# Decoder layer: the norm and low-rank products of the gated attention moved, group by group, between its filling turns; the ends of both attentions without phantom units

## The chip, the cores and the metric

One core of one Trainium2 chip runs the whole program. The metric is the device time of one execution, in microseconds (us). The engines are TensorE (PE in the rows; its weight loads are PEld), VectorE (DVE), ScalarE (ACT), GpSimd (POOL) and SyncE (SP), which issues all DMAs. Each engine works through its own queue in order; semaphores make one wait for another.

## The reference, cut to what matters

The input x has 32 sequences of 64 tokens with 256 channels: 2048 tokens. The layer is

```python
x = x + gated_attention(layernorm(x))
x = x + cross_attention(layernorm(x), ctx)
x = x + experts(layernorm(x))          # 8 experts, the best 2 of each token
```

The gated attention is, for each of 16 heads of 128 channels,

```python
q, k, v, w = (silu(conv4(h @ W)) for W in (Wq, Wk, Wv, Ww))   # h = layernorm(x)
w    = l2norm(w)
g    = log_sigmoid(h @ Wf1 @ Wf2)        # low rank: h @ Wf1 is 128 wide for all heads
beta = sigmoid(h @ Wb)                   # one number for each head and token
# a scan over time with decays g and writes beta*w; softmax over its slots; output o
gate = h @ Wg1 @ Wg2 + bg2
o    = rmsnorm(o) * norm_w * sigmoid(gate)
y    = o @ Wo
```

All is float32; wide products are made of three products of high and low parts.

## The kernel before

**The opening.** x lies in SBUF as x_all, 16 pairs of sequences (PAIRS) of 128 tokens each, in 4 groups (GROUPS) of 512 tokens. `layernorm_block` (lines 98 to 178) issues six loads on one semaphore: the constants, x, Wf1g1, Wb, norm_w and Wo. DVE waits for all six, takes statistics of all 16 pairs (lines 140 and 143), ACT takes a square root (161), DVE inverts it (146) and normalises a group at a time (153), PE turns it (176), ACT keeps it as xT_all (165). `lowrank_block` (181 to 235) then makes, a group at a time, h @ Wf1 and h @ Wg1 (209) and the beta products (212); ACT applies the sigmoid (225) and keeps f1T (226), DVE keeps g1T (232); at the end 16 small transposes (217) turn beta. A third block multiplies Wo by norm_w on DVE (2146) and clears padding on POOL (2150 to 2153). Every block ends with a barrier of all engines.

**The gated attention.** `gsa_block` (from 238) works on 64 units (UNITS), one for each group and head, in a pipeline four units deep (LIVE = 4). A turn, `body(b, ...)`, finishes unit b (turned output, Wo product), does scores and values of b+1, the q and k products, decays and key-query products of b+2, and the v and w products of b+3. Three filling turns, b = -3, -2, -1 with live = 1, 2, 3, come ahead of the loop and leave out what has no unit yet. The loop runs b = 0 to 63 in full, so that its last three turns also work on the phantom units 64, 65 and 66; for these the tensors have padding. In each engine the order of a turn is written out by hand. On PE: `turn_wdec, turn_v (b+1), project_k (b+2), score_product (b+1), project_q (b+2), turn_score (b+1), turn_o (b), gate_product, decays_chan (b+2), project_v (b+3), turn_probs (b+1), project_out (b), project_w (b+3), probs_wdec (b+1), decay_logits (b+3), key_query, sum_w (b+2), outputs (b+1)`. project_* are line 510, turn_wdec is 517, score_product 533, sum_w 619. At the start of each group (`group_start`) PE clears the output banks (633) and POOL splits the inputs of the next group in high and low parts (`split_inputs`, 399 and 401), for the last group those of a phantom one. POOL also splits the weights of unit b+3 (419, 421) and the output of unit b (433, 437). At a group's end DVE adds the output banks to x_all (940). SP loads the weights of the next unit but one as soon as all readers are through.

**The rest.** Semaphores are cleared, `cross_prep_block` (1267) prepares the cross attention: its loads, norm and weight splits. `cross_block` (1414) has 64 units too (16 pairs times 4 groups of 4 heads), the same depth of four, three filling turns and a loop of full turns with phantom units at its end: project_k and project_q (1555, 1563) work on unit b+3, turn_shares (1585) on b+1, project_out (1596) on b. After a pair's last unit DVE adds the output to x (1776) and takes statistics (1779). `experts_block` follows and stores the result; its products of 8 columns with 128x128 stationary tiles are line 1883.

Of the kernel before, what the change touches and what calls it, by code (L numbers as in the profile page):

```python
# [7 lines left out]
F32 = mybir.dt.float32  # L8
# [6 lines left out]
P = 128  # L15
B, T, HID = 32, 64, 256
TOKENS = B * T
CDIM = 128
# [79 lines left out]
def layernorm_block(nc, sems, tag, x_all, xT_all, ident, load=None, prefetch=(), prefetched=None):  # L98


    with ExitStack() as ctx:
        def sb(name, shape, dt=F32):
            return ctx.enter_context(nc.sbuf_tensor(f"{tag}_{name}", shape, dt))

        def sem(name):
            return sems(f"{tag}_{name}")

        stats = sb("stats", [P, PAIRS, 6])
        moments = sb("moments", [P, PAIRS, 2])
        eps = sb("eps", [P, 1])  # L110
        std = sb("std", [P, PAIRS])
        rstd = sb("rstd", [P, PAIRS])
        xn = sb("xn", [P, 2, NP, HID])
        turned = [ctx.enter_context(nc.psum_tensor(f"{tag}_turned{k}", [P, G], F32)) for k in range(2 * KH)]
        loaded = sem("loaded")
        eps_set = sem("eps_set")
        stats_done = sem("stats_done")
        moments_done = sem("moments_done")
        std_done = sem("std_done")
        rstd_done = sem("rstd_done")  # L120
        xn_done = sem("xn_done")
        turned_done = sem("turned_done")
        kept = sem("kept")
        block = ctx.enter_context(nc.Block())

        @block.sync
        def _(sp):
            if load is not None:
                for dst, src in load:
                    sp.dma_start(dst, src).then_inc(loaded, 16)  # L130
            for dst, src in prefetch:
                sp.dma_start(dst, src).then_inc(prefetched, 16)

        @block.vector
        def _(dve):
            dve.memset(eps[:], EPS).then_inc(eps_set, 1)
            if load is not None:
                dve.wait_ge(loaded, 16 * len(load))
            for p in range(PAIRS):
                dve.bn_stats(stats[:, p, :], x_all[:, p, :]).then_inc(stats_done, 1)  # L140
            for p in range(PAIRS):
                dve.wait_ge(stats_done, p + 1)
                last = dve.bn_aggr(moments[:, p, :], stats[:, p, :])
# [2098 lines left out]
```

## Time and profile before

| | us |
|---|---|
| median of 3 runs | 1775.43 (1774.72 to 1776.04) |
| the profiled execution, its own time | 1777.11 |
| its span, first to last instruction | 1775.3 |
| mean granted TensorE clock | 0.976 of full |
| PE busy | 1666.2 (94%) |
| gated attention, first projection to last output product | 75.3 to 1146.5 |
| cross attention, first projection to last product | 1197.9 to 1643.6 |

A row of the timeline has a start, a duration, the engine, the line, the operation, what it writes and reads, how many instructions are merged in it, and in brackets how long the engine was idle before it and who ended that. A granted clock of 1.00 is 2.4 GHz, one of 0.50 is 1.2 GHz.

### The profile page before, as it was taken

What the parts mean: (1) busy time and instruction counts of PE and PEld (TensorE: products, weight loads), DVE (VectorE), ACT (ScalarE), POOL (GpSimd) and SP (SyncE); (2) the same over time, 40 slices, a digit from 0 to 9 for tenths busy, and PEclk for the clock granted to TensorE, in tenths of its full rate; (3) what the DMA queues carried; (4) which work ended last, traced back from release to release, by engine and by line L of the source; (5) the groups of instructions that cost most, each with busy time, mean ns of one, the idle gap of its engine ahead of it and who ended that gap; (6) DMA issues with size and microseconds to landing.
All of it is one profiled execution on the core that took longest, in us unless ns stands there. A gap on an engine that the chain in (4) does not pass through costs nothing. (4 is left out here: it accounts for less than half of the span.)

```text
span 1775.3 us, 42504 instructions
## 1 busy us (share of the span) xinstructions
PE 1666.2 (94%) x15058; PEld 1394.9 (79%) x15058; DVE 1347.5 (76%) x2416; ACT 1225.2 (69%) x4093; POOL 786.1 (44%) x1180
## 2 busy tenths in 40 slices
PE   3699999999999999999999999849999999999898
PEld 1378888888888888888888888737888888888686
DVE  2278888888888888888888888745776776776776
ACT  1278888878888878888878888746666666666210
POOL 0366666666666666666676666531110110110210
PEclk9899999999999999999999999968999999999899
DMA  2011111101111111011101110040000000000000
GB/s 106 31 46 45 40 34 45 45 30 45 45 45 36 39 45 45 30 45 45 45 30 45 45 45 30 31 176 39 1 0 0 0 0 0 0 0 0 9 16 24
DMA packets 16607, 61.14 MB, mean 34 GB/s; under 512 B 2104, under 2 KB 6336, under 8 KB 15552
## 3 DMA queue, kind: packets, MB, share of 16 engines
q1 hardware_dynamic: 16576, 60.75, 10.2%
q8 instruction: 16, 0.26, 0.1%
q14 instruction: 15, 0.12, 0.0%
HBM read 58.65 MB, written 2.10 MB: 34 GB/s over the span
## 5 line engine op out<-in xcount | busy, mean ns | idle before, releaser
L510 PE MATMUL bank<-x_high,w_high 128*128 (+1 forms) x532 | 228.0, 429 | 11.3 <-issue 5.8
L510 PE MATMUL bank<-x_high,w_low 128*128 (+1 forms) x532 | 209.7, 394 | 0.0
L510 PE MATMUL bank<-x_low,w_high 128*128 (+1 forms) x532 | 209.6, 394 | 0.0
L809 DVE SCALAR_TENSOR_TENSOR w_chan<-bank,head_weights,w_chan 128x504 f32<-128x504 f32 (+2 forms) x198 | 144.2, 728 | 42.3 <-ACT w_chan L683 42.2
L421 POOL TENSOR_TENSOR w_low<-head_weights,w_high 128x1024 fp32r<-128x1024 f32 x67 | 160.8, 2400 | 5.4
L809 DVE SCALAR_TENSOR_TENSOR v_chan<-bank,head_weights,v_chan 128x504 f32<-128x504 f32 (+2 forms) x201 | 146.2, 728 | 17.2 <-ACT v_chan L683 14.7
L446 POOL TENSOR_TENSOR wdec<-w_chan,expDneg 128x512 f32<-128x512 f32 x66 | 85.0, 1288 | 161.8 <-ACT w_chan L735 161.8
L809 DVE SCALAR_TENSOR_TENSOR q_chan<-bank,head_weights,q_chan 128x504 f32<-128x504 f32 (+2 forms) x198 | 144.0, 728 | 2.3
L809 DVE SCALAR_TENSOR_TENSOR k_chan<-bank,head_weights,k_chan 128x504 f32<-128x504 f32 (+2 forms) x198 | 143.6, 725 | 2.1 <-ACT k_chan L683 2.1
L683 ACT ACTIVATE q_chan<-bank,head_weights 128x512 f32<-128x512 f32 x66 | 45.4, 687 | 125.5 <-PE bank L510 125.5
L510 PEld LDWEIGHTS bank<-x_high,w_high 128*128 128x128 f32 x532 | 101.3, 190 | 25.7 <-issue 6.7
L510 PEld LDWEIGHTS bank<-x_high,w_low 128*128 128x128 f32 x532 | 100.4, 189 | 23.8
L1677 ACT CAST x_pc_high<-x_bank 128x256 fp32r<-128x256 f32 x65 | 24.2, 373 | 126.4 <-PE x_bank L1614 126.4
L510 PEld LDWEIGHTS bank<-x_low,w_high 128*128 128x128 f32 x532 | 101.6, 191 | 11.8
L1525 POOL COPY x_ctxg<-ctx_all 128x128 f32 (+1 forms) x18 | 5.2, 290 | 233.6 <-PE x_bank L1620 233.6
L561 PEld LDWEIGHTS bank<-cst,gtmp 128*128 128x128 f32 x528 | 69.3, 191 | 31.5 <-issue 31.5
L719 ACT ACTIVATE probs<-bank,nmax 128x128 f32<-128x128 f32 x260 | 92.0, 365 | 0.4
L1722 DVE COPY x_q_chan<-x_bank 128x512 f32<-128x512 f32 x66 | 45.7, 692 | 57.2 <-PE x_bank L1576 56.9
L789 ACT ACT_TABLE_LOAD x66 | 84.7, 1283 | 1.2
L783 ACT ACT_TABLE_LOAD x66 | 84.7, 1283 | 1.2
L437 POOL TENSOR_TENSOR o_low<-o_chan,o_high 128x512 fp32r<-128x512 f32 x64 | 83.2, 1300 | 5.1
L1726 DVE TENSOR_TENSOR x_k_tok<-x_bank,x_rr 128x512 f32<-128x512 f32 x67 | 46.3, 691 | 49.1 <-ACT x_rr L1669 49.1
(257 smaller groups left out, 5598.7 us busy)
## 6 DMA issues: line engine op xcount, KB each, us to landing
head_weights<-in_w_heads SPq DMA_DIRECT2D x67, 648.5 KB, 3.9
x_all<-in_x SPq DMA_DIRECT2D x1, 2048.0 KB, 8.6
Wo<-in_Wo SPq DMA_DIRECT2D x1, 2048.0 KB, 10.4
prep_raw<-in_xWq SPq DMA_DIRECT2D x2, 1024.0 KB, 7.1
prep_Wo<-in_xWo SPq DMA_DIRECT2D x2, 1024.0 KB, 9.9
experts<-in_experts SPq DMA_DIRECT2D x1, 2048.0 KB
out<-x_all SPq DMA_DIRECT2D x16, 128.0 KB, 1.7
prep_raw<-in_xWk SPq DMA_DIRECT2D x1, 1024.0 KB, 8.2
```

The lines of the kernel that those rows point to most:

```text
L421: pool.tensor_tensor(w_low[par][:], hw[par][:, 0:W_F2], w_high[par][:], ALU.subtract).then_inc(S["w_low_s"], 1)
L437: pool.tensor_tensor(o_low[:], o_chan[:], o_high[:], ALU.subtract).then_inc(S["o_low_s"], 1)
L446: pool.tensor_tensor(wdec[par][:], w[par][:], expDneg[:], ALU.mult).then_inc(S["wdec_s"], 1)
L510: last = pe.matmul(bank[:], weights[par][:, cols], inputs[:, turn, kk, :], start=(kk + i == 0), stop=(kk == KH - 1 and i == 2))
L561: last = pe.matmul(pc(bank4, p), pc(gtmp, p), span, start=True, stop=True)
L683: act.activation(dst[:], bank[:], ACT.Copy, scale=weights[:, c:c + 1]).then_inc(S[step], 1)
L719: last = act.activation(pc(probs, p), pc(bank1, p), ACT.Exp, bias=nmax[:, p:p + 1], accum_out=Z[:, p:p + 1])
L783: act.preload_act_table_set("silu_and_others")
L789: act.preload_act_table_set("natural_log_exp_and_others")
L809: dve.scalar_tensor_tensor(out=d3[:, :, shift:T], in0=x3[:, :, 0:T - shift], scalar=weights[:, c:c + 1], in1=d3[:, :, shift:T], op0=ALU.mu ...
L1722: dve.tensor_copy(q[:], bank2[:]).then_inc(S["q_s"], 1)
L1726: dve.tensor_tensor(heads(k_tok), heads(bank0), over(rr[:, 0:QH], P), ALU.mult).then_inc(S["k_tok_s"], 1)
```

## The change

- The three opening blocks are gone; their work is part of `gsa_block`. x comes in four loads, one for each group, each with a semaphore; the loads are x of group 0, constants, weights of head 0, Wf1g1, Wb, x of group 1, weights of head 1, x of groups 2 and 3, norm_w, Wo.
- Ahead of each filling turn, and once more ahead of the loop, every engine runs `before(step)` for step = 0 to 3: low-rank products and betas of group `step`, and norm and transposes of group `step + 1`. Step 0 also norms group 0. The steps use the two output banks as scratch. Step 2 also multiplies Wo by norm_w on DVE.
- Square root and sigmoid are replaced by Ln and Exp of one table; beta is 1/(1 + exp(-z)), computed with tokens on partitions, so that nothing is turned.
- The last group is a loop of its own; its last four turns are written out with `left` = 4, 3, 2, 1, and leave out what would work on a phantom unit. The last group splits no inputs. In it POOL copies f1 by a product with ones. The last eight units of the cross attention are written out in the same way. No tensor is padded; the last two weight loads and their waits are gone.

```diff
-            layernorm_block(nc, sems, "ln1", x_all, xT_all, ident, load=[
-                (cst[:], ins["consts"]), (x_all[:], x_view), (Wf1g1[:], ins["Wf1g1"]), (Wb[:], ins["Wb"]),
-                (norm_w[:], ins["norm_w"]), (Wo[:], ins["Wo"])])
-            lowrank_block(nc, sems, xT_all, f1T, g1T, beta[:, 0:GROUPS], Wf1g1, Wb, ident)
...
+            before(0)
             body(-3, None, 1, live=1)
+            before(1)
             body(-2, None, 0, live=2)
+            before(2)
             body(-1, None, 1, live=3)
-            with eng.Fori(0, GROUPS) as g:
+            before(3)
+            with eng.Fori(0, GROUPS - 1) as g:
...
+            with eng.Fori(GROUPS - 1, GROUPS) as g:
+                if group_start is not None:
+                    group_start(g, last=True)
+                with eng.Fori(0, H // 2 - 2) as j:
+                    for par in range(2):
+                        body(g * H + j * 2 + par, j * 2 + par, par, left=LIVE + 1)
+            g = GROUPS - 1
+            for h in range(H - 4, H):
+                body(g * H + h, h, h % 2, left=min(LIVE, H - h))
...
+            # tensor engine
+            def turn_x(g):
+                pe.wait_ge(xn_s, g + 1)
+                if g >= 1:
+                    pe.wait_ge(g1_kept, g)
+                    pe.wait_ge(beta_exp_s, g)
+                ...
+            def low_rank(g):
+                pe.wait_ge(xT_kept, KH * (g + 1))
+                pe.wait_ge(low_in, 32)
+                for n in range(2):
+                    for kk in range(KH):
+                        last = pe.matmul(scratch[n], Wf1g1[:, kk, n, :], xT_all[:, kk, group_cols(g)], ...)
+                last.then_inc(low_x, 1)
+            def beta_products(g):
+                pe.wait_ge(f1_kept, g + 1)
+                for p in range(NP):
+                    for kk in range(KH):
+                        at = slice(g * G + p * P, g * G + (p + 1) * P)
+                        last = pe.matmul(scratch[0][:, p * H:(p + 1) * H], xT_all[:, kk, at], Wb[:, kk, :], ...)
+                last.then_inc(beta_x, 1)
+            def before(step):
+                if step == 0:
+                    turn_x(0)
+                low_rank(step)
+                beta_products(step)
+                if step + 1 < GROUPS:
+                    turn_x(step + 1)
+                if step == 3:
+                    pe.wait_ge(g1_kept, GROUPS)
+                    pe.wait_ge(beta_exp_s, GROUPS)
...
+            # vector engine
+            def before(step):
+                if step == 0:
+                    statistics(0)
+                    normalise(0)
+                    statistics(1)
+                keep_g1(step)
+                finish_beta(step)            # add 1, reciprocal
+                if step + 1 < GROUPS:
+                    normalise(step + 1)
+                if 1 <= step and step + 2 <= GROUPS - 1:
+                    statistics(step + 2)
+                if step == 0:
+                    statistics(2)
+                if step == 2:
+                    scale_Wo()
...
+            # scalar engine
+            def before(step):
+                if step == 0:
+                    deviation(0)             # Ln, Exp
+                    keep_xT(0)
+                keep_low_f1(step)
+                exp_beta(step)
+                if step + 1 < GROUPS:
+                    deviation(step + 1)
+                    keep_xT(step + 1)
...
+            # GpSimd
+            def before(step):
+                if step == 0:
+                    weights_there(0, 0)
+                    split_weights(0, 0)
+                    pool.wait_ge(xT_kept, KH)
+                    split_inputs(0, 0)
+                    pool.wait_ge(f1_kept, 1)
+                    keep_f1(0, 0)
+                if step == 1:
+                    pool.wait_ge(beta_s, 1)
+                if step == 3:
+                    pool.wait_ge(xT_kept, KH * GROUPS)
+                    pool.wait_ge(f1_kept, GROUPS)
+                    pool.wait_ge(beta_s, GROUPS)
+                    pool.wait_ge(Wo_s, 1)
...
             # body of the tensor engine, and alike on the others
-                project_v(b + 3, other)
-                if live > 2:
+                if left > 3:
+                    project_v(b + 3, other)
+                if live > 2 and left > 1:
                     turn_probs(b + 1, other)
...
             # cross attention
-            with eng.Fori(0, UNITS // (2 * QUADS)) as m:
+            with eng.Fori(0, UNITS // (2 * QUADS) - 1) as m:
                 for u in range(2 * QUADS):
                     body(m * (2 * QUADS) + u, u)
+            for u in range(2 * QUADS):
+                b = UNITS - 2 * QUADS + u
+                body(b, u, left=min(LIVE, UNITS - b))
```

## Rows read from the trace of the kernel before

**Rows 1.** The page: busy time by engine, and one of the costliest groups.

```profile
PE 1666.2 (94%) x15058; PEld 1394.9 (79%) x15058; DVE 1347.5 (76%) x2416; ACT 1225.2 (69%) x4093; POOL 786.1 (44%) x1180
...
L437 POOL TENSOR_TENSOR o_low<-o_chan,o_high 128x512 fp32r<-128x512 f32 x64 | 83.2, 1300 | 5.1
```

**Rows 2.** Stages: length, busy time and instructions by engine, granted clock, DMA.

```profile
0.00:25.30 25.30, 0.00 (x0) 0.00 (x0) 8.11 (x39) 1.59 (x2) 0.20 (x4) 1.00 0.53 186
...
33.00:60.40 27.40, 23.19 (x64) 7.98 (x64) 2.83 (x5) 5.43 (x9) 0.00 (x0) 1.00 0.00 1
60.40:75.30 14.90, 1.02 (x3) 0.18 (x3) 3.59 (x2) 1.28 (x1) 12.20 (x17) 0.60 0.25 90
75.30:80.60 5.30, 5.30 (x13) 4.14 (x14) 1.50 (x3) 0.69 (x1) 3.95 (x4) 0.50 0.00 0
...
109.30:1146.50 1037.20, 1030.44 (x9863) 889.00 (x9861) 882.86 (x1352) 857.36 (x2432) 671.38 (x968) 1.00 0.12 40
```

**Rows 3.** Timeline of the opening, all engines.

```profile
15.49 5.32 DVE L140 BATCH_NORM_STATS2 ln_stats<-x_all 128x6 f32<-128x256 f32 x16 [14.62 <-DMA Wo<-in_Wo]
...
21.96 1.28 ACT L161 ACT_TABLE_LOAD   x1 [21.96 <-DVE ln_moments L143]
...
25.32 4.80 PE L176 MATMUL ln_turned<-cst,ln_xn 128*128 128x128 f32 x24 [25.32 <-DVE ln_xn L153]
27.33 1.07 ACT L165 COPY xT_all<-ln_turned 128x512 f32<-128x512 f32 x2 [3.76 <-PE ln_turned L176]
27.33 1.38 DVE L153 TENSOR_SCALAR ln_xn<-x_all,ln_moments,ln_rstd 128x256 f32<-128x256 f32 x4 [0.78 <-PE ln_turned L176]
...
39.62 3.70 PE L209 MATMUL low<-xT_all,Wf1g 128*128 128x512 f32 x8 [1.14 <-ACT f1T L226]
...
61.26 3.05 DVE L2146 TENSOR_SCALAR Wo<-Wo,norm_w 128x4096 f32<-128x4096 f32 x1 [0.33 <-PEq L183]
...
69.45 2.34 POOL L401 TENSOR_TENSOR x_low<-xT_all,x_high 128x1024 fp32r<-128x1024 f32 x1
```

**Rows 4.** DMA issues: KB each, median us from issue to landing.

```profile
cst<-in_consts SPq DMA_DIRECT2D x1, 224.0 KB, 2.7
```

**Rows 5.** Timeline of PE alone, late: eight small products in the expert stage.

```profile
1677.82 1.84 PE L1883 MATMUL e_small<-gate_w,e_xg 128*128 128x8 f32 x16
```

**Rows 6.** Timeline of PE alone, the filling turns and the first full turn.

```profile
75.29 0.77 PE L510 MATMUL bank<-x_high,w_high 128*128 128x512 f32 x1 [5.79 <-issue]
...
82.83 0.40 PE L510 MATMUL bank<-x_high,w_high 128*128 128x512 f32 x1
...
93.19 0.66 PE L517 MATMUL bank<-cst,wdec 128*128 128x128 f32 x4
...
95.89 1.16 PE L533 MATMUL bank<-qk,wdec_tok 128*128 128x128 f32 x8 [0.21 <-DVE wdec_tok L820]
...
109.27 0.60 PE L517 MATMUL bank<-cst,wdec 128*128 128x128 f32 x4
```

**Rows 7.** Timeline of PE alone around the last group's first turn.

```profile
888.00 0.60 PE L517 MATMUL bank<-cst,wdec 128*128 128x128 f32 x4
...
905.76 0.60 PE L517 MATMUL bank<-cst,wdec 128*128 128x128 f32 x4
```

**Rows 8.** Timeline of the gated attention's end: PE, then DVE.

```profile
1098.24 0.60 PE L517 MATMUL bank<-cst,wdec 128*128 128x128 f32 x4
...
1114.28 0.60 PE L517 MATMUL bank<-cst,wdec 128*128 128x128 f32 x4
...
1145.63 1.27 DVE L940 TENSOR_TENSOR x_all<-x_all,outacc 128x512 f32 x2
```

**Rows 9.** Timeline of the cross attention's end.

```profile
1630.27 0.50 PE L1555 MATMUL x_bank<-Wk_high,x_ctx_high 128*128 128x512 f32 x1
...
1636.90 0.50 PE L1555 MATMUL x_bank<-Wk_high,x_ctx_high 128*128 128x512 f32 x1
...
1645.03 0.41 DVE L1776 TENSOR_TENSOR x_x_new<-x_all,x_outacc 128x256 f32<-128x256 f32 x1
```

More of the change, by code:

```diff
@@ L473, in body @@
                     sum_y(b, par)
[L474 removed]
+                if left > 3:
+                    weights_there(b + 3, other)
                 if live > 3:
                     split_Wo_high(b, par)
[L477 removed]
+                if left > 3:
+                    split_weights(b + 3, other)
                 if live > 3:
[L479 to L480 removed]
+                    split_Wo_low(b, par, left < LIVE)
+                if live > 1 and left > 2:
                     halve_bias(b + 2, par)
@@ L766, in body @@
                     square_o(b, par)
-                if live > 1:
+                if live > 1 and left > 2:
                     exp_logits(b + 2, par)
@@ L771, in body @@
                     norm_o_of(b, par)
-                if live > 1:
+                if live > 1 and left > 2:
                     log_sigmoid(b + 2, par)
@@ L775, in body @@
                     tap_k(b + 2, par)
-                if live > 2:
+                if live > 2 and left > 1:
                     exp_scores(b + 1, other)
-                if live > 1:
+                if live > 1 and left > 2:
                     exp_down(b + 2, par)
                     exp_up(b + 2, par)
-                tap_v(b + 3, other)
-                if live > 1:
+                if left > 3:
+                    tap_v(b + 3, other)
+                if live > 1 and left > 2:
                     act.preload_act_table_set("silu_and_others")
@@ L790, in body @@
                     log_w(b + 2, par)
-                tap_w(b + 3, other)
-                if live > 1:
+                if left > 3:
+                    tap_w(b + 3, other)
+                if live > 1 and left > 2:
                     norm_w_of(b + 2, par)
-            act.preload_act_table_set("natural_log_exp_and_others")
-            run_units(body, act)
+            run_units(body, act, before)
         @block.vector
@@ L916, in body @@
                     gate_o(b, par)
-                if live > 1:
+                if live > 1 and left > 2:
                     conv_k1(b + 2, par)
@@ L1525, in keep_ctx, with body @@
                 pool.tensor_copy(ctxg[buf][:], ctx_all[:, pair, :]).then_inc(pair_ctx_in, 1)
-            def body(b, u, live=LIVE):
+            def body(b, u, live=LIVE, left=LIVE):
                 ahead = u + 3
-                if ahead % QUADS == 0:
+                if ahead % QUADS == 0 and (not isinstance(b, int) or (b + 3) // QUADS + 1 < PAIRS):
                     pair, buf = (b + 3) // QUADS + 1, (ahead // QUADS + 1) % 2
@@ L1632, in body @@
                     project_out(b, quad_of(u))
-                if live > 1:
+                if live > 1 and left > 2:
                     scores(b + 2)
-                if live > 2:
+                if live > 2 and left > 1:
                     late_ctx(b + 1, buf_of(u + 1))
@@ L1697, in body @@
                     keep_early_ctx(b + 1)
-                if live > 1:
+                if live > 1 and left > 2:
                     exp_scores(b + 2)
```

452 lines of the change are left out of this document (206 added, 246 removed).

## The prediction, made before the kernel was run

> **What bounds the kernel now.** I read the page's busy table first, then the stages, then the timeline at the places that the change touches. PE is busy 94% of the span [rows 1], and from the first full turn to the last output product 1030.4 of 1037.2 us at the full clock [rows 2]. A full turn there takes 16.04 us, from 1098.24 to 1114.28 [rows 8], and PE has no gap in it. Inside the loop nothing can be won without taking work from PE. What is left is at the ends. Before the first projection at 75.29 [rows 6] PE does 30 us of work in 75: it has nothing up to 25.3, its low-rank products keep it at 23.2 of 27.4, and from 60.4 to 75.3 it does 1.0 us, while DVE scales Wo, a barrier passes and POOL splits x and weights [rows 2, 3]. The other ends are the last three turns of each attention, in which PE is fully busy, partly for units that do not exist.
>
> The profiled execution has 1777.11 us, a span of 1775.3 and 1.8 around it. The median of the runs is 1775.43. The sum below is a difference; I take it off both.
>
> **The opening, step by step.** The measure is the first turn_wdec of the loop, now at 109.27 [rows 6].
>
> *Data.* DVE starts at 15.49, and what ended its wait is the load of Wo, the last and largest of six [rows 3]. Now it needs only the first quarter of x and, because every engine waits for POOL's constants, the constants, which are second. The constants took 2.7 us from issue to landing at the head of the queue [rows 4]; the first 25.3 us moved 186 GB/s on average [rows 2], which is 4.7 MB mostly within the first 15.5, some 330 GB/s once it ran; a quarter of x, 0.5 MB, then adds 1.6. I let DVE start at 5.6 (4.5 to 8).
>
> [...]
>
> *Norm of group 0.* Statistics of 16 pairs took 21.96 - 15.49 = 6.5 us with their aggregates [rows 3], so four take 1.6. Ln and Exp of 4 numbers a partition: 0.6 with their waits, and no table load in the way, where the square root had one of 1.28. Normalising four pairs takes 1.4 and copying 1.1 [rows 3]. The transposes start at 9.3. In the trace the first eight took from 25.32 to the copy at 27.33, 2.0 us, the other sixteen 2.8 with their waits [rows 3]; so these eight ran at the low clock, though the record shows no change, and I take 1.1 for eight at the full one. xT of group 0 is kept at 12.5.
>
> *One step.* Low-rank products 3.7; f1 copy 0.6; beta products, eight with 128x128 stationary tiles and 16 columns, not in the trace, nearest the eight with 8 columns in 1.84 [rows 5], of which I take 1.7 to the start of the next; Exp 0.35 and DVE's add and reciprocal 0.55 (small operations; 0.6 to 1.2 together); normalise 1.4; transposes 1.1. Together 9.4, and all of it in series, since every one of these waits for the one before, PE idling about 3.0 of it. In step 0 the products also start at the low clock. At 75.3 to 80.6 the clock was at 0.50 [rows 2] and 12 products spaced 0.43 instead of 0.23 cost 2.4 us; I take that as the price of one low stretch. Step 0 ends at 12.5 + 2.4 + 9.4 = 24.3. POOL splits weights and x beside it (3.4 us each: a copy of 1.04 and [rows 3] 2.34), ready at about 16.
>
> *Filling turn -3*: 12 products and 8 small ones at full clock, 3.9. It ends at 28.2. *Step 1*: 37.6. *Turn -2*: its q products wait for the log-sigmoid's exponential, which ACT now starts only after the two copies of step 1, so they start 1.9 later, at 39.5; from there to the next turn took 82.83 to 93.19, 10.4 [rows 6], so 49.9. *Step 2*: 59.3. *Turn -1*: DVE is late by the scaling of Wo, 3.05 [rows 3], queued ahead of this turn: it ends normalising at 58.2, scaling at 61.2, and one convolution and the scaled transpose (0.65 each) put the score product at 62.6. From it to the first full turn took 95.89 to 109.27, 13.4 with the clearing of the output banks [rows 6]: 76.0 without step 3. *Step 3* has no norm and no transposes: 3.7 + 0.6 + 1.7 + 0.35 = 6.35. The first full turn starts at 82.3. Gain 27.0.
>
> PE waits about 3 us three times here. It has lost its clock after the wait from 60.4 [rows 2]; in stage 33 to 60.4, with gaps of about 1.1 us [rows 3], it kept it. A wait of 2.5 to 3 us is between. I charge one more low stretch: gain 24.6, bounds 27.0 and, with all three, 19.8.
>
> **The last group's start.** Its first turn takes 905.76 - 888.00 = 17.76 [rows 7] instead of 16.04, because POOL splits the inputs of a group that does not exist (2.34 and its copy [rows 3]) ahead of what ACT and then PE wait for. That goes: 1.7. The f1 copy made by a product costs POOL 0.7 more a unit, between 0.6 and the 1.3 of a product of that size [rows 1]; POOL waits over 2 us in every turn afterwards for ACT, which hides it.
>
> **The end of the gated attention.** Turn 61 loses v, w and decay-logit products (3.8 us on PE), but its k and q convolutions on DVE and the silus on ACT keep their times: it ends 1.7 earlier, at 1112.6. Turn 62 is then a chain of unit 63's scores: coefficients 0.6, transposed copy 0.6, scores 1.0, unit 62's scaling and the decays 1.2 on DVE, transposes 0.6, maximum 0.6, gate 0.6, POOL's output split 0.65 + 1.30 [rows 1] with waits 2.1, project_out 1.65, values 1.1, mask 0.7, outputs 1.1; the four exponentials of the scores (1.4) lie beside the gate. That is 12.2: 1124.8. Turn 63: squares and norm 2.3, scaling 0.7, transposes 0.5, gate 0.7, POOL 2.0, project_out 1.65: the additions start at 1132.7 instead of 1145.63 [rows 8], 12.9 less. PE idles in pieces of 2 to 4 us, so I charge one low stretch: 10.5 (8 to 12.9).
>
> **The end of the cross attention.** A turn takes 6.63 [rows 9]. Turn 61 ends at 1629.3, 1.0 earlier than now, as it lacks 2.4 us of products but waits for DVE; turn 62 waits for softmax sums of unit 63 (2.4), then transposes 0.6, project_out 1.5, context products and copies 1.8; turn 63 is project_out, 1.6. The addition starts at about 1637.3 instead of 1645.03 [rows 9]: 7.7; with project_out at the low clock once, 6.6 (5 to 7.7).
>
> **Small things.** Seven semaphores more to clear between the attentions; no row shows one clear, and I bound it by nothing and by the shortest instructions shown, 1.84 / 16 = 0.115 [rows 5]: 0 to 0.8, I take 0.3. POOL's padding work at the cross preparation lay beside a load: nothing.
>
> **Sum.** 24.6 + 1.7 + 10.5 + 6.6 - 0.3 = 43.1 less. The profiled execution would be 1734.0, the median 1775.4 - 43.1 = 1732.3; I say 1732.
>
> **Rivals.**
> 1. *The clock is lost at every one of these waits* (p 0.15). Two more low stretches in the opening, one more in each drain: 2 x 2.4 + 2.4 + 1.1 = 8.3 more: 1740.6. For it: three waits of 3 us. Against: the clock survived gaps in 33 to 60.4.
> 2. *The clock is never lost after its first rise* (p 0.15): 2.4 + 2.4 + 1.1 better: 1726.4.
> 3. *The steps do not interleave with the turns* (p 0.07). If PE's serial steps also delay ACT and DVE, because nothing of a turn lies beside a step, each of the three turns pays the 3 us idle of a step once more, and DVE starts at 8 instead of 5.6: some 12 more, 1744.
> 4. *The opening stays at the low clock throughout* (p 0.03). PE has about 47 us of work there (4 steps of 5.4, turns of 4, 10 and 12); at half speed this adds up to 40: 1772, about no change.
> 5. *Slower: the branches of the loops start to cost* (p 0.03). The turns of both attentions stand in loops of two and of eight units: 30 and 7 rounds. The last group is a second copy of the gated turn behind a loop of its own. If its code must be fetched at each round's branch, PE stands at it. From 1.2 us for each of the 37 rounds (43.1 / 37) the gain is gone, at 2 us the time would be 1732 + 74 = 1806. Against it: PE passes every branch now without a gap (1030.4 of 1037.2). The Trainium skill (Runtime: NRT & Kernel Launch, "Instruction fetch mechanics") says that a taken branch to code outside the fetched pages stalls until it is fetched; by it the new copy of the loop would be at risk, and the trace of before shows no such stall at the old one.
>
> **How the numbers follow.** The forecast itself has 0.57, its own range 1728 to 1737. Rivals 1 and 2 reach to 1741 and 1726. The range 1725 to 1743 leaves out rivals 3 (half), 4 and 5, and some of the forecast's own error: about 0.15. What this measurement can tell from no change is 0.2%, 3.6 us: faster 0.96 (forecast, 1, 2, 3 and most of 4), within it 0.01, slower 0.03 (rival 5).
>
> **What would show it.** Right: the first DVE statistics before 8 us; the first loop turn_wdec near 82 to 87; full turns still 16.04 apart; the last group's first turn no longer than the others; the additions after the last unit 32 to 38 us after turn 61 starts, instead of 47.4; no products of units past 63. Wrong: PE's steps longer than 9.4, because the beta products or the small DVE and ACT operations cost more than I say; a granted clock of 0.50 for most of the opening; a gap at a loop's branch; the drains longer because POOL's output split comes later than the chain says.

## The result and the profile after

The changed kernel takes 1743.97 us (median of 4, 1743.16 to 1744.12) beside 1775.45 of the kernel before (1774.72 to 1776.04): ratio 0.9822, 95% interval 0.9805 to 0.9839. It is faster by 31.5 us where 43.1 were forecast; the time lies 12 us over the forecast and 1 us over the upper end of its range. The profiled execution has 1744.12 and a span of 1742.3, 33.0 less than the span before. (The profiled execution of the kernel before was itself 1.7 over its median; so 33.0 between the spans is 31.5 between the medians.)

The page's busy line, which answers to [rows 1]:

```profile
PE 1640.5 (94%) x14763; PEld 1378.0 (79%) x14763; DVE 1319.2 (76%) x2368; ACT 1190.2 (68%) x3987; POOL 766.4 (44%) x1138
```

The timeline of PE at the first full turn [rows 6], the last group's first turn [rows 7] and turn 62, and of DVE at the additions [rows 8]:

```profile
91.43 0.86 PE L491 MATMUL bank<-cst,wdec 128*128 128x128 f32 x4
...
870.73 0.60 PE L491 MATMUL bank<-cst,wdec 128*128 128x128 f32 x4
886.75 0.60 PE L491 MATMUL bank<-cst,wdec 128*128 128x128 f32 x4
...
1093.86 0.60 PE L491 MATMUL bank<-cst,wdec 128*128 128x128 f32 x4
...
1117.42 1.28 DVE L999 TENSOR_TENSOR x_all<-x_all,outacc 128x512 f32<-128x512 f32 x2 [5.10 <-PE outacc L554]
```

The stages of the changed kernel: opening, full turns, gated end from turn 61 (1079.23), preparation, cross turns, its last turns, experts. Columns as in [rows 2].

```profile
0.00:91.43 91.43, 66.10 (x365) 47.52 (x366) 46.73 (x97) 35.08 (x80) 22.88 (x35) 0.89 0.23 81
91.43:1079.23 987.80, 983.28 (x9402) 848.35 (x9401) 841.08 (x1289) 817.06 (x2315) 647.39 (x920) 1.00 0.12 40
1079.23:1117.42 38.19, 26.23 (x232) 22.05 (x230) 18.34 (x29) 16.91 (x65) 13.27 (x26) 0.84 0.00 1
1117.42:1170.63 53.21, 19.74 (x81) 15.64 (x81) 23.68 (x66) 20.28 (x27) 16.07 (x11) 0.63 0.40 145
1170.63:1591.10 420.47, 415.67 (x4028) 339.30 (x4029) 290.80 (x651) 278.73 (x1458) 51.10 (x136) 0.99 0.01 5
1591.10:1610.50 19.40, 14.76 (x136) 11.77 (x132) 7.90 (x21) 5.01 (x15) 0.00 (x0) 0.83 0.00 1
1610.50:1742.30 131.80, 114.71 (x528) 93.33 (x528) 90.71 (x221) 17.13 (x31) 15.69 (x11) 0.93 0.05 17
```

Laid against the same points of before, the 33.0 us come out like this:

| stretch | forecast | measured |
|---|---|---|
| opening, to the first full turn (109.27 to 91.43) | 24.6 | 17.8 |
| the first full turn itself | 0 | -0.5 |
| last group's first turn (17.76 to 16.02) | 1.7 | 1.7 |
| gated end, turn 61 to the additions (47.39 to 38.19) | 10.5 | 9.2 |
| additions to the first turning of ctx (17.53 to 18.45) | -0.3 | -0.9 |
| cross filling turns | 0 | 0.8 |
| cross rounds, 7 times 0.22 | 0 | 1.6 |
| cross end (50.77 to 45.91 from unit 56's output products) | 6.6 | 4.9 |
| experts (130.27 to 131.80) | 0 | -1.5 |
| sum | 43.1 | 33.0 |

So the opening holds 6.8 of the 10 us that are missing. PE's timeline there: in turn the transposes (L442), the low-rank (L450) and beta products (L459) of steps 0 to 3.

```profile
9.96 1.97 PE L442 MATMUL outacc<-cst,xn 128*128 128x128 f32 x8 [3.45 <-DVE xn L827]
13.09 5.39 PE L450 MATMUL outacc<-xT_all,Wf1g 128*128 128x512 f32 x8 [1.16 <-ACT xT_all L668]
19.16 1.96 PE L459 MATMUL outacc<-Wb,xT_all 128*128 128x16 f32 x16 [0.68 <-ACT f1T L672]
26.27 1.97 PE L442 MATMUL outacc<-cst,xn 128*128 128x128 f32 x8 [5.16 <-DVE xn L827]
...
32.68 3.60 PE L450 MATMUL outacc<-xT_all,Wf1g 128*128 128x512 f32 x8
...
41.24 1.97 PE L442 MATMUL outacc<-cst,xn 128*128 128x128 f32 x8 [2.33 <-DVE xn L827]
...
65.38 1.97 PE L442 MATMUL outacc<-cst,xn 128*128 128x128 f32 x8 [2.33 <-DVE xn L827]
...
84.15 3.60 PE L450 MATMUL outacc<-xT_all,Wf1g 128*128 128x512 f32 x8
```

Two things are to be seen. PE waits 5.16 us for the normalisation of group 1, where the forecast had about 2.3 and where the two later ones have it. And all four sets of transposes take 1.97 us, the price at the low clock (it is 1.06 to 1.10 in versions below that hold the clock). DVE and POOL at that first wait, and then the line's 16 instructions together (ns min/median/max, first and last start):

```profile
22.11 4.11 DVE L827 TENSOR_SCALAR xn<-x_all,moments,rstd 128x256 f32<-128x256 f32 x4
22.26 1.06 POOL L321 CAST w_high<-head_weights 128x1024 fp32r<-128x1024 f32 x1 [2.48 <-DVE beta L839]
23.40 2.34 POOL L323 TENSOR_TENSOR w_low<-head_weights,w_high 128x1024 fp32r<-128x1024 f32 x1
```

```profile
L827 DVE TENSOR_SCALAR xn<-x_all,moments,rstd x16: 315/406/2502, 7.8 to 64.9; 128x256 f32<-128x256 f32 x16
```

Four instructions that take 1.38 in [rows 3] and 1.28 for the groups 2 and 3 here took 4.11, and one of them 2502 ns, beside a subtraction of POOL of 2.34 us. POOL is released by beta (it waits for DVE's reciprocal), so its split starts 0.15 us after DVE turns to normalising. The clock, in stretches of the same trace:

```profile
16.60:23.40 6.80, 3.84 (x21) 2.43 (x19) 2.65 (x6) 1.20 (x4) 1.68 (x2) 1.00 0.28 119
23.40:30.20 6.80, 3.93 (x14) 3.45 (x15) 4.41 (x11) 1.07 (x2) 2.54 (x2) 0.50 0.00 0
30.20:40.50 10.30, 8.04 (x40) 5.38 (x38) 4.16 (x9) 2.58 (x6) 0.61 (x1) 1.00 0.00 0
40.50:47.30 6.80, 6.06 (x19) 5.10 (x20) 4.36 (x14) 2.29 (x5) 0.00 (x0) 0.50 0.01 2
47.30:64.40 17.10, 13.44 (x89) 8.98 (x87) 8.55 (x15) 10.69 (x21) 6.67 (x8) 1.00 0.12 39
64.40:71.20 6.80, 5.82 (x22) 5.34 (x23) 5.77 (x8) 2.29 (x5) 0.00 (x0) 0.50 0.01 2
```

The clock is at its lower level from each of the three waits on, and the transposes and the filling turn behind each pay for it.

### The profile page after: what moved, and what is told of

Same layout as the page of the kernel before. It is cut to its first block and busy times, and to the rows that moved or that the text cites. A ratio compares the mean times of both kernels' runs of the same rounds, so it can differ in the third digit from the quotient of the medians.

```text
span 1742.3 us, 41371 instructions
## 1 busy us (share of the span) xinstructions
PE 1640.5 (94%) x14763; PEld 1378.0 (79%) x14763; DVE 1319.2 (76%) x2368; ACT 1190.2 (68%) x3987; POOL 766.4 (44%) x1138
## 5 line engine op out<-in xcount | busy, mean ns | idle before, releaser
L484 PE MATMUL bank<-x_high,w_high 128*128 (+1 forms) x512 | 220.9, 431 | 3.2 <-ACT gtmp L704 3.2
L484 PE MATMUL bank<-x_low,w_high 128*128 (+1 forms) x512 | 203.2, 397 | 0.0
L484 PE MATMUL bank<-x_high,w_low 128*128 (+1 forms) x512 | 202.8, 396 | 0.0
L866 DVE SCALAR_TENSOR_TENSOR w_chan<-bank,head_weights,w_chan 128x504 f32<-128x504 f32 (+2 forms) x192 | 139.8, 728 | 37.8 <-ACT w_chan L693 37.8
L323 POOL TENSOR_TENSOR w_low<-head_weights,w_high 128x1024 fp32r<-128x1024 f32 x64 | 153.9, 2404 | 5.2
L866 DVE SCALAR_TENSOR_TENSOR v_chan<-bank,head_weights,v_chan 128x504 f32<-128x504 f32 (+2 forms) x192 | 139.8, 728 | 5.9 <-ACT v_chan L693 3.5
L866 DVE SCALAR_TENSOR_TENSOR k_chan<-bank,head_weights,k_chan 128x504 f32<-128x504 f32 (+2 forms) x192 | 139.2, 725 | 4.5 <-ACT k_chan L693 4.5
L866 DVE SCALAR_TENSOR_TENSOR q_chan<-bank,head_weights,q_chan 128x504 f32<-128x504 f32 (+2 forms) x192 | 139.6, 727 | 2.3
L1599 POOL COPY x_all<-x_x_new 128x256 f32 (+1 forms) x16 | 10.0, 625 | 167.5 <-DVE x_stats L1843 167.5
```

The lines of the kernel that those rows point to most:

```text
L323: pool.tensor_tensor(w_low[par][:], hw[par][:, 0:W_F2], w_high[par][:], ALU.subtract).then_inc(S["w_low_s"], 1)
L484: last = pe.matmul(bank[:], weights[par][:, cols], inputs[:, turn, kk, :], start=(kk + i == 0), stop=(kk == KH - 1 and i == 2))
L866: dve.scalar_tensor_tensor(out=d3[:, :, shift:T], in0=x3[:, :, 0:T - shift], scalar=weights[:, c:c + 1], in1=d3[:, :, shift:T], op0=ALU.mu ...
```

## The experiments

Theory A: POOL's split slows DVE's normalisation. Theory B: PE's clock, lost at every wait of a step, takes the rest. Rivals: the loads of x and Wo slow DVE; the clock is not on the path; the parts of the change disturb each other. Ratios are to the kernel before on the same chip.

**The changed kernel again.** No edit.

> The changed kernel itself, once more, beside the kernels of this group: its first measurement was 1743.97 (1743.16 to 1744.12). The executions of the variants spread over 2 to 6 us. If the places where the clock falls and rises differ from one execution to the next, the changed kernel spreads as much (some 1739 to 1745) and its low-clock stretches in the opening and the experts lie elsewhere; if not, it comes out at 1743.5 to 1744.5 again.

Measured: 1744.20 (1743.87 to 1746.42), ratio 0.9818 (0.9804 to 0.9831). The median repeats, single executions vary by 2.6. In this trace the normalisation of group 0 took 4.20 instead of 2.10, beside POOL's subtraction, which had started at 9.24 instead of 9.84; the first full turn starts at 93.27 instead of 91.43. How much of the split falls on group 0 differs from one execution to the next; where a version is compared by its trace, both are given below.

**POOL splits later (theory A against the loads).**

```diff
                     weights_there(0, 0)
+                    pool.wait_ge(xn_s, 1)
                     split_weights(0, 0)
...
                     pool.wait_ge(beta_s, 1)
+                    pool.wait_ge(xn_s, 2)
```

> The changed kernel with one edit: GpSimd splits the weights of units 0 and 1 only after VectorE has normalised group 0 and group 1. In the trace of the changed kernel these two normalisations took 2.10 and 4.11 us, the next two 1.28 each, and the two long ones lie beside GpSimd's split. Theory 1 (GpSimd's subtraction slows VectorE): both take 1.3 to 1.4 again, PE's wait ahead of the second transposes falls from 5.16 to about 2.4, the first full turn starts 3 us earlier (88 instead of 91.4), the time is about 1740.5. Rival (the loads of x and Wo that write into the memory at 8 and 22 us slow VectorE): the 4.11 stay, the time stays within 0.5 of 1744. Second rival (the time is set by something else there): the normalisations are short again but the first full turn stays at 91.

Measured: 1739.47 (1737.85 to 1740.35), ratio 0.9788 (0.9775 to 0.9802); first full turn at 87.99. DVE's normalisations and the line's statistics in this version:

```profile
7.90 1.38 DVE L829 TENSOR_SCALAR xn<-x_all,moments,rstd 128x256 f32<-128x256 f32 x4 [0.67 <-ACT rstd L665]
...
21.77 1.28 DVE L829 TENSOR_SCALAR xn<-x_all,moments,rstd 128x256 f32<-128x256 f32 x4
```

```profile
L829 DVE TENSOR_SCALAR xn<-x_all,moments,rstd x16: 315/407/414, 7.9 to 61.5; 128x256 f32<-128x256 f32 x16
```

No instruction is over 414 ns, with the same loads under way. Theory A holds and is worth 3.4 us at the first full turn (5.3 against the second profile).

**POOL's split moved beside another group.**

```diff
                 if step == 1:
-                    pool.wait_ge(beta_s, 1)
+                    pool.wait_ge(beta_s, 2)
```

> The changed kernel with one number changed: GpSimd waits for the beta of group 1, not of group 0, before it splits the weights of unit 1. The split then starts as VectorE turns to normalising group 2. Theory (GpSimd's split slows whatever VectorE normalises beside it): the normalisation of group 1 takes 1.28 instead of 4.11, that of group 2 takes 4.1 instead of 1.28; PE waits 2.33 ahead of the second transposes and 5.2 ahead of the third, and the time stays within 1 us of the changed kernel's. Rival (group 1's normalisation was slow for a cause of its own, such as Wo's load): group 1 stays at 4.1, group 2 at 1.28.

Measured: 1743.80 (1741.19 to 1744.63), ratio 0.9808 (0.9794 to 0.9821). The slow normalisation moved with POOL; first the groups 1 and 2 on DVE, then POOL:

```profile
25.27 1.29 DVE L827 TENSOR_SCALAR xn<-x_all,moments,rstd 128x256 f32<-128x256 f32 x4
40.25 4.53 DVE L827 TENSOR_SCALAR xn<-x_all,moments,rstd 128x256 f32<-128x256 f32 x4
...
41.55 2.34 POOL L323 TENSOR_TENSOR w_low<-head_weights,w_high 128x1024 fp32r<-128x1024 f32 x1
```

That settles the cause: it is POOL's split, not the group, the load or the step.

**Products of zeros in the waits (theory B).**

```diff
                 if step + 1 < GROUPS:
+                    for _ in range(20 if step == 0 else 9):
+                        pe.matmul(bank3[:], zeros[:, 0:P], zeros[:], start=True, stop=True)
                     turn_x(step + 1)
```

> The changed kernel with products of zeros (128x512 bf16 into bank3) on PE ahead of the transposes of groups 1, 2 and 3: 20 in step 0 and 9 in steps 1 and 2, about what fits into the waits of 5.16, 2.33 and 2.33 us. Nothing else changes. Theory (the waits cost PE its clock, and the low clock costs time): the granted clock stays at 1.00 from its first rise until the loop, the transposes take 1.1 instead of 1.97, the twelve products behind each stretch 2.4 less at most; the first full turn starts 5 to 7 us earlier and the time is 1737 to 1739. Rival (the chain over VectorE and ScalarE sets the pace, PE's clock matters little): the clock stays up, the time falls by 1 to 3 us. Second rival (such products do not keep the clock, or they delay the transposes): 1744 to 1746.

Measured: 1740.16 (1735.69 to 1742.13), ratio 0.9787 (0.9773 to 0.9802). The execution profiled had the slow normalisation of group 0 (4.20), as the second profile of the changed kernel; against that one the first full turn is at 89.30 instead of 93.27. Its clock at the three waits, then PE at the first and the third:

```profile
23.00:30.00 7.00, 6.17 (x37) 3.55 (x37) 5.85 (x10) 0.61 (x3) 3.60 (x3) 1.00 0.01 1
...
40.00:47.00 7.00, 6.64 (x27) 4.15 (x25) 5.63 (x17) 2.72 (x8) 0.00 (x0) 0.76 0.00 0
...
64.00:71.00 7.00, 6.45 (x40) 5.02 (x39) 6.99 (x11) 2.29 (x5) 0.00 (x0) 1.00 0.00 0
```

```profile
28.98 1.10 PE L442 MATMUL outacc<-cst,xn 128*128 128x128 f32 x8 [0.83 <-DVE xn L829]
...
33.55 3.60 PE L450 MATMUL outacc<-xT_all,Wf1g 128*128 128x512 f32 x8
...
65.18 1.09 PE L442 MATMUL outacc<-cst,xn 128*128 128x128 f32 x8 [0.38 <-DVE xn L829]
...
81.64 3.60 PE L450 MATMUL outacc<-xT_all,Wf1g 128*128 128x512 f32 x8
```

The clock holds at the first and the third wait and in part at the second. What a low stretch costs is read from the start of the transposes to the next low-rank products:

| behind the wait of | changed kernel | with products of zeros | difference |
|---|---|---|---|
| step 0 (turn -3) | 6.41 | 4.57 | 1.8 |
| step 1 (turn -2) | 15.48 | 13.73 | 1.8 |
| step 2 (turn -1) | 18.77 | 16.46 | 2.3 |

Together 5.9, or 2.0 each, and a little more for the second if the clock had held there in full; 2.4 was charged. The first full turn gains only 4.0 on the second profile, since three losses stand against this: the first low-rank products, ahead of any product of zeros, took 5.97 instead of 5.22; the nine products of zeros of step 1, for a part at the low clock, took 3.37 and put its transposes off by 0.7; step 3 took 0.4 more. Theory B holds: the low stretches lie on PE's path, though the first full turn gained less than the 5 to 7 us expected.

**The normalisation taken out of the chain.** VectorE and ScalarE; PE is not touched.

```diff
+                if step + 1 < GROUPS:
+                    dve.wait_ge(xT_x, step + 1)
+                    normalise(step + 1)
                 keep_g1(step)
                 finish_beta(step)
-                if step + 1 < GROUPS:
-                    normalise(step + 1)
...
+                if step + 1 < GROUPS:
+                    deviation(step + 1)
                 keep_low_f1(step)
                 exp_beta(step)
                 if step + 1 < GROUPS:
-                    deviation(step + 1)
                     keep_xT(step + 1)
```

> The changed kernel with VectorE normalising group step + 1 ahead of keeping g1 and finishing beta of group step (its scale is made by ScalarE ahead of f1), so that PE's transposes wait only for the copies of f1 and g1 and for the exponential of beta. Theory (the price of a step is its chain of waits in series): PE's waits of 5.16, 2.33 and 2.33 us ahead of the transposes fall to 0.5 to 0.9 each, 7 us together, and the clock isn't lost at them, which is worth some more: first full turn at 80 to 84, the time 1733 to 1737. Rival (the clock is lost all the same): only the 7 us, 1737. Second rival (VectorE then runs late for the filling turns, since statistics and normalisation are queued ahead of the convolutions): gain under 4 us, 1740 to 1744.

Measured: 1731.85 (1731.11 to 1733.32), ratio 0.9750 (0.9737 to 0.9764): 12 us under the changed kernel. The first full turn starts at 81.69, 9.7 sooner than in the first profile of the changed kernel and 11.6 sooner than in the second. PE's waits are short, and two of the three sets of transposes run at the full clock:

```profile
23.77 1.07 PE L442 MATMUL outacc<-cst,xn 128*128 128x128 f32 x8 [0.40 <-ACT beta_exp L678]
...
34.94 1.06 PE L442 MATMUL outacc<-cst,xn 128*128 128x128 f32 x8 [0.40 <-ACT beta_exp L678]
...
56.35 1.93 PE L442 MATMUL outacc<-cst,xn 128*128 128x128 f32 x8 [0.84 <-DVE g1T L834]
```

Three of its normalisations still lie beside POOL (4.29, 3.78, 4.59 us), now off PE's path but for the first and the last.

**Two groups ahead, and POOL later.** Group 1 is normalised ahead of the first low-rank products, groups 2 and 3 at the end of steps 0 and 1:

```diff
+                if step + 2 < GROUPS:
+                    statistics(step + 2)
+                    dve.wait_ge(xT_x, step + 2)
+                    normalise(step + 2)
```

> The changed kernel with both edits that helped, taken further: VectorE normalises group 1 ahead of the first low-rank products and groups 2 and 3 at the end of steps 0 and 1, ScalarE makes each scale as early, and GpSimd splits weights or inputs only after VectorE's normalisation of that place is done. The version with the early normalisation alone took 1731.85; in it three normalisations still lay beside GpSimd and took 4.29, 3.78 and 4.59 us. Theory (VectorE is slowed by GpSimd's subtractions only, and PE's chain pays for it): all four take 1.3 to 1.4, the first transposes start at 9.3 instead of 12.2, the wait of 0.84 in step 2 goes to 0.4, the first full turn starts at 78 to 79 instead of 81.7, the time is 1728 to 1729. Rival (GpSimd's splits, now later, set the start of the filling turns' projections): the turns start later by up to 2, the time is 1730 to 1732.

Measured: 1732.91 (1728.59 to 1734.54), ratio 0.9750 (0.9736 to 0.9763). All four normalisations take 1.38 to 1.51 and the first full turn starts at 79.43, 2.3 before the version above, yet the total can't be told from it. Its trace shows where that went: the cross filling turns took 23.7 instead of 22.8, the cross end 0.8 more and the experts 131.8 instead of 130.2. Each of these stages starts or ends at the low clock, and the clock rises at another place in them; what sets that place is not shown.

**Products of zeros beside that order** (eight ahead of the first transposes, four ahead of the low-rank products, two in the short waits).

> The kernel of the two-ahead order with products of zeros on PE: eight before the first transposes, four before the first low-rank products, two in each short wait of steps 0 to 2. It asks what the clock is still worth in the opening. If the low clock of the first products is what costs (low-rank products of 5.4 us instead of 3.6, transposes 1.97 instead of 1.1): 2 to 3 us less than the two-ahead order, 1725 to 1727. If the chain's other steps set the pace: within 0.5 of it. If products of zeros do not raise the clock or delay the real ones: equal or 1 us more.

Measured: 1731.14 (1729.09 to 1731.65), ratio 0.9740 (0.9726 to 0.9753), first full turn at 78.15: 1.3 earlier. The intervals of the totals overlap; once the waits are short, the products of zeros are worth 1.3 us at the first full turn.

**The ends alone, behind the old opening.** The three old blocks in front, the third without its clearing of padding on POOL; the steps taken out of the gated attention.

> The opening of the kernel before (its three blocks and barriers), with the changed kernel's loops, last group and ends of both attentions. By the two traces the opening's part is 17.8 of the 31.5 us between the medians, so this should be 1761 to 1762. By the forecast, in which the ends were worth 18.5, it should be 1757. If the parts are not additive, because the clock's stretches fall elsewhere, up to 2 us to either side. The first full turn should start at 109.3, the turn of the last group's start last 16.0, the additions come 38.2 after turn 61 starts.

Measured: 1761.37 (1759.23 to 1762.09), ratio 0.9913 (0.9897 to 0.9928): 15.6 us under the kernel before on the same chip. Not all of that comes from the ends. The first full turn started at 106.97, and not at 109.3 as expected:

```profile
106.97 0.60 PE L597 MATMUL bank<-cst,wdec 128*128 128x128 f32 x4
```

Without POOL's clearing of the padding, Wo's scaling takes 2.35 and the gated attention starts sooner; so 2.3 us of the opening's gain do not come from the steps; the clearing is the likely cause. Laid against the kernel before as in the table above (the spans are 16.1 apart), the rest of this version gives 13.8: the last group's first turn 1.7, the gated end 10.2 (the additions came 37.2 after turn 61 starts), the cross end 3.8 and the rounds 1.6, against 1.5 lost in the gap between the attentions and 2.0 in the experts. The forecast's 18.5 for the ends was thus 4.7 too many here, and 3.3 too many in the changed kernel. The opening of the changed kernel is another 15.5 shorter (106.97 to 91.43); with the 15.6 of this version that makes 31.1 of the 31.5, so the parts add up.

**The old cross attention behind the new gated one.**

> The changed kernel with the cross attention of the kernel before (one loop of eight rounds, the phantom units at its end, padded tensors). In the traces the change gained in the cross attention 1.6 us at its rounds (seven times 0.22 on PE, which the forecast did not have), 4.85 at its end (forecast 6.6) and 0.8 in its filling turns, and the experts lost 1.5 behind it, in a stretch at the low clock. Theory 1 (all of this hangs on the cross attention's code): each round's start costs 0.22 again, the last addition comes 6.5 to 7.2 later against the first product, the experts take 130.3 instead of 131.8, and the time is 1744 + 5.5 = 1749 to 1750. Rival (the 0.22 at the rounds and the experts' stretch hang on when the stage starts, not on its code): the rounds stay at 6.63, the time is 1744 + 4.9 = 1748 to 1749, with or without the experts' 1.5.

Measured: 1749.22 (1746.43 to 1750.74), ratio 0.9844 (0.9831 to 0.9858): between the medians the cross attention's end is worth 5.3, at its own place 4.8. There, from the output products of unit 56 to the last addition are 50.75 us, as before, instead of 45.91. The 0.22 at each round does not come back. Output products of units 7 and 8, a round's border, in the kernel before and in this version:

```profile
1267.97 0.39 PE L1596 MATMUL x_outacc<-WvWo_high,x_pc_high 128*128 128x256 f32 x1
1274.82 0.38 PE L1596 MATMUL x_outacc<-WvWo_high,x_pc_high 128*128 128x256 f32 x1
```

```profile
1238.87 0.39 PE L1655 MATMUL x_outacc<-WvWo_high,x_pc_high 128*128 128x256 f32 x1
1245.50 0.39 PE L1655 MATMUL x_outacc<-WvWo_high,x_pc_high 128*128 128x256 f32 x1
```

6.85 there, 6.63 here, with the same loop. So the 1.6 us are not won by the cross attention's code, and they are not always won: in all five versions in which VectorE normalises earlier, with the same loop in the cross attention, six of the seven rounds start with 6.85 or more again, and the 56 turns take 372.7 as before instead of 371.1. What PE waits for there is VectorE, whose output addition and statistics of a pair come just ahead; the border in the kernel before, and in the version with the early normalisation:

```profile
1274.21 0.68 PE L1585 MATMUL x_bank<-cst,x_shares 64*64 64x64 f32 x16 [0.15 <-DVE x_shares L1718]
```

```profile
1235.03 0.68 PE L1647 MATMUL x_bank<-cst,x_shares 64*64 64x64 f32 x16 [0.38 <-DVE x_shares L1783]
```

In the middle of a round VectorE's reciprocal starts 0.34 after the statistics. At the start of a round it starts 0.49 to 0.55 after them in the kernel before, 0.58 to 0.86 in six of the seven rounds of the version with the early normalisation, and 0.35 to 0.38 in the changed kernel. Between the two lies the end of VectorE's loop, and the trace shows no engine for which it waits there. Why this costs more in one kernel than in another stays open; the 1.6 us are not a gain of the change. In the version with the old cross attention the experts took 130.3 instead of 131.8.

**Products of zeros at the gated end too.** 2 to 11 of them in each wait of the last two turns, into bank0, which nothing uses there.

> As the kernel with the fillers, and products of zeros into the unused bank0 in the last two turns of the gated attention too, in number about what fits into PE's waits there (0.7 to 2.9 us). In the changed kernel the additions came 38.2 us after turn 61 started, output products at the low clock took 2.9 instead of 1.65, the turning of the output 1.11 instead of 0.60. Theory (the low clock at this end costs what the forecast charged once, 2.4): the additions come 2.5 to 3.5 sooner, time 2 to 3 us under the version without them, about 1723. Rival (GpSimd's output splits and ScalarE's squares set the pace): under 1 us.

Measured: 1727.81 (1722.74 to 1727.90), ratio 0.9715 (0.9702 to 0.9728), 3.3 under the version without them: the best of all. From turn 62's start to the additions 20.41 us, where the changed kernel has 23.56 and the version without them 24.87; PE's timeline and the addition:

```profile
1080.14 0.60 PE L507 MATMUL bank<-cst,wdec 128*128 128x128 f32 x4
...
1100.55 1.28 DVE L1030 TENSOR_TENSOR x_all<-x_all,outacc 128x512 f32<-128x512 f32 x2 [3.87 <-PE outacc L570]
```

**And at the cross end and the experts' start.**

> As the version with fillers in the opening and the gated end (1727.81), with products of zeros also in the last two turns of the cross attention (8 and 4) and at the start of the experts (8 ahead of the first transposes, 2 ahead of the gate's products, 8 ahead of the turning of the first gates). Theory (low-clock stretches after each wait cost 1.2 in the last output products and 1.5 to 4 in the experts' start): the experts' stage takes 127 to 129 instead of 130.2 or 131.8, the last addition of the cross attention comes 1.2 sooner, the time is 1723 to 1725. Rival (VectorE's gates set the start of the experts and PE's clock there only lengthens its wait): the stage stays at 130.2, gain 0 to 1.5, 1726 to 1727.8.

Measured: 1728.50 (1726.71 to 1729.01), ratio 0.9728 (0.9714 to 0.9741): nothing won. The cross end came 1.5 sooner (17.06 instead of 18.55 from unit 60's output products), but the experts took 133.6. The products of zeros waited for their own constant and then ran at the low clock, ahead of transposes that were already due:

```profile
1595.98 3.19 PE L2034 MATMUL e_bias<-e_fill 128*128 128x512 bf16 x7 [4.75 <-POOL e_fill L1964]
1598.97 1.81 PE L1985 MATMUL e_turned<-cst,e_xn 128*128 128x128 f32 x8
```

The transposes started 7.7 after the last addition instead of 4.3.

## Why the prediction was wrong, by its steps

The mechanism of the gain was right: it lies at the ends, the steps take their place between the filling turns, and no phantom unit is worked on. Two terms of the opening failed, by 3.4 and by 3.5 us. "Normalise 1.4" left out what POOL's split does to DVE, a cause that the forecast did not have; and "I charge one more low stretch" took one where there were three. The ends fell short by 3.0 besides.

1. *What bounds the kernel, and full turns.* Right: full turns stay 16.04 apart (870.73 to 886.75 is the last group's first, 16.02), PE is busy 94%, and all is won at the ends.
2. *Data and norm of group 0.* DVE starts at 5.46 (forecast 5.6), the transposes at 9.96 (9.3) or 12.11 in the second profile: the normalisation took 2.10 or 4.20 instead of 1.4.
3. *One step: the first step that failed.* "Normalise 1.4" was mis-sized: in step 0 it took 4.11, because POOL's split of the next weights lies beside it. The forecast looked for what a POOL split delays in its own queue ("ready at about 16") and not for what it does to DVE. With group 0 it cost 3.4 us, by the version that moves the split. The rest of the step was right: from the low-rank products to those of beta 4.27 (forecast 4.3), from there to the transposes 4.29 (4.0).
4. *"I charge one more low stretch": the second.* The clock fell at all three waits, as rival 1 said (chance 0.15). The trace of the kernel before had shown gaps of 1.1 us that kept the clock and the long wait from 60.4 that lost it, and nothing of 2.5 to 3 us; the waits of 2.33 and 5.16 here lost it. The three stretches cost 5.9 together, 2.0 each, against 2.4 charged for one. So 3.5 is missing here.
5. *The opening's sum.* Without the one charged stretch it was 82.3 for the first full turn, measured 91.43, or 9.1 more: 3.4 for the collision and 5.9 for the clock leave -0.2. Smaller errors cancel in it: the products of step 0 cost 0.6 less at the low clock than charged, and in step 3 it took 2.57 from the beta products to the clearing of the banks, instead of 2.05.
6. *The last group's start.* Right, 1.7. *The gated end.* The chain was nearly right: with PE's clock held it takes 35.0 (14.63 + 20.41) where the steps added up to 34.4. (The terms listed for turn 62 make 11.9, and not the 12.2 that the forecast uses.) The low clock took 3.2 there instead of 2.4, and 1.3 to 4.5 in the versions with the same code at this end.
7. *The cross end.* Too much by 1.7: turns 61 and 62 save 0.75 each (DVE sets them), and the last output products ran at the low clock (the addition came 2.97 after they started, against 1.73 where the clock was up).
8. *Small things.* The gap behind the gated attention grew by 0.9, over the bound of 0.8; nothing here shows why. Two items that the forecast did not have, the 1.6 at the rounds and the experts' -1.5, cancel.
9. *The other rivals.* In the changed kernel branches cost nothing (rival 5): no gap stands at any round. But that "PE passes every branch now without a gap" held for the gated attention alone: in the cross attention the kernel before lost 0.22 at each of seven rounds, and so do five of the versions. It is 1.6 us in all, far from rival 5's 43. The steps do interleave (rival 3): turn -2 took 13.9 against 12.3, turn -1 with the clearing behind it 17.5 against 16.7, and the low stretches explain both. Two numbers meet the measured time by luck: rival 3's 1744, whose mechanism did not occur, and rival 1's 1740.6 with the 3.4 of POOL's collision, since its price of a stretch was too high and the ends fell short.

The clue to the collision stood in the kernel before. Wo's scaling on DVE took 3.05 us beside POOL's clearing [rows 3], and takes 2.35 with POOL idle, in the version with the ends alone; and of two equal clearings on POOL, the one beside it took 2.67, the other 0.52:

```profile
62.10 2.67 POOL L2151 MEMSET f1T<- 128x512 f32 x1
64.72 0.52 POOL L2152 MEMSET g1T<- 128x512 f32 x1
```

## What to carry to other kernels

When a step of one engine is moved into a stretch where another engine was idle, look at what GpSimd does at that moment, not only at queues and semaphores: a tensor_scalar of VectorE with source and result in SBUF cost three times its row beside a GpSimd split. In a chain of small dependent steps, take out of the chain what does not depend on it (here the normalisation, 9.7 to 11.6 us at the first full turn) before anything else; here that shortened the waits and kept the clock at two of three. The price of a low stretch is read over the stretch itself, and not from what is left of it at the end of the stage. Totals that differ by 2 or 3 us say little while later stages vary by as much with the same code (the gated end 36.3 to 39.5, the experts 130.2 to 132.3): read the gain at the stage's own border.

## What the runs showed of the hardware

**A tensor_scalar of VectorE and work of GpSimd held each other up for about the length of an instruction.** One tensor_scalar of 128x256 f32 took 2502 ns instead of 406 beside a 2.34 us subtraction of GpSimd, which itself was not slowed; four of them took 2.10 instead of 1.38 beside a cast of GpSimd (group 0 in the first profile of the changed kernel), and the cast took 1.23 instead of 1.04; a clearing on GpSimd took 2.67 instead of 0.52 beside VectorE's scaling. Statistics (BATCH_NORM_STATS2, 1.41 for four) were not slowed beside the same subtraction (10.75 beside 10.54 in the version with the later split). The Trainium skill (SBUF — State Buffer, "Who interferes with whom") says that the two share one pair of ports as an exclusive lock, which VectorE needs where it runs in a two-port mode; these rows agree with it, though none shows VectorE's mode.

**Products of zeros held the clock or raised it, but cost their own time at the clock that they found**: 0.21 us each at the full clock, 0.43 at the low one (nine took 2.10, seven took 3.19). Twelve of them ahead of the first low-rank products brought these from 5.23 to 3.70. They paid inside waits of known length, as at the gated end, and not at the start of the experts, where the real products were due.

**The experts' stage has more than one length with the same code**: 130.2 or 130.3 in four of the profiles, 131.8 or 131.9 in seven, 132.3 in one. In the kernel before (130.3) the clock rises 15.6 us after the last addition, and PE works through the wait for the gates. In the changed kernel (131.8) it rises 2 us sooner, PE is done early, waits 2.53 us instead of 1.46, and has the clock at 0.66 in the 5 us behind it.
